# A quantised FFN: half-tile inverses of block sizes as a power on GpSimd instead of a reciprocal on VectorE

## The chip, the cores and the metric

The kernel runs on one core of one Trainium2 chip. The metric is the device time of the whole launch in microseconds, as the median of the runs. TensorE, VectorE, ScalarE and GpSimd are called PE, DVE, ACT and POOL in the rows, as the profile does.

## What is computed

A transformer block of two layers over 4096 tokens (16 x 256) of 256 features. The first layer adds a product with a context matrix that is picked per token, then a mixture of eight experts. The second adds cross attention, then the quantised FFN. Only that last part is touched by the change:

```python
def fake_quant_nvfp4(x, global_scale):
    xb = x.reshape(sh[:-1] + (sh[-1] // BLOCK, BLOCK))          # blocks of 16
    amax = jnp.max(jnp.abs(xb), axis=-1, keepdims=True)
    sc = jnp.clip(amax / FP4_MAX * global_scale, 0.0, FP8_MAX)
    sc8 = sc.astype(jnp.float8_e4m3fn).astype(jnp.float32)
    dq = sc8 / global_scale
    ...
    a = jnp.clip(jnp.abs(xb) / safe_dq, 0.0, FP4_MAX)
    q = jnp.sign(xb) * _FP4_VALS[jnp.digitize(a, _FP4_MIDS)]
    return (q * dq).reshape(sh)
...
gate_out = nvfp4_linear(x, gate_w, s_in[0])
up_out = nvfp4_linear(x, up_w, s_in[0])
hidden = jax.nn.silu(gate_out) * up_out
return nvfp4_linear(hidden, down_w, s_in_down[0])
```

Each block of 16 values is divided by its size, rounded to a 4-bit grid and multiplied by the size again. The division is done as a product with an inverse, and it is these inverses that the change moves.

## The kernel before

The earlier stages (context product, experts, attention) end at about 568 us of the profiled execution. After them comes the FFN, which is the stretch that matters here. Its 32 tiles of 128 tokens are taken four at a time, so there are eight groups, g = 0 to 7. Of a tile, `xq` holds the 256 quantised input features ("rows"), and `hq` the 1024 quantised inner values ("hidden"), two tiles to a buffer.

What VectorE does in one pass of `group(g, ...)`, in order:
- `rows_sizes` and `hidden_sizes` (L1862, L1864, L1891): block maxima of the rows of group g + 1 and of the inner tiles of group g, by halving;
- `block_scales` (L1868 to L1873): rounds the sizes to FP8 and makes `scb` (the scale to multiply by), `sc32` and the inverse `inv16`. The three live in the spare tile `ctxs`, so their rows read `ctxs<-ctxs`. Columns 0 to 63 belong to the rows (`rows_c`), 64 to 319 to the inner tiles, 128 for each pair of tiles (`pair_c`);
- `rows_scaled` (L1895) and `rows_quantised` (L1903, L1906, L1911): the rows times their inverses, clamped, rounded, times `scb`. The result `xq` lets TensorE transpose (L1439), ScalarE copy (L971) and TensorE run the gate and up matmuls (L1448, L1457) of the next tiles;
- `hidden_scaled(0)` (L1900), clamped, rounded, `hidden_quantised(0)` (L2165): the first pair of inner tiles, whose `hq` TensorE transposes (L1469) and multiplies with the down weights (L1480);
- `product` (L2173) four times: silu(gate) times up of the new tiles, from PSUM to `hh`. Between them stand `hidden_scaled(1)`, its clamp and rounding, `hidden_quantised(1)`, and `results` (L2180), which adds the down product to the residual.

ScalarE runs silu (L979), copies of `hh` to `wraw` (L987), absolute values (L991), the normalised rows (L787, L791, L792) and the copies of transposes (L971, L1008). Group 0 stands alone, groups 1 to 6 run in a hardware loop of three turns with two groups each, and group 7 has no rows to quantise and no new tiles. `st.link` makes an instruction's successor on VectorE wait for its end. GpSimd's work ends before the FFN: its last elementwise operation is in the attention stage, and between 600 us and the end it has no instruction.

Each engine takes its instructions in the written order, and semaphores join them: TensorE waits for `xq` and `hq` from VectorE, VectorE's first product waits for TensorE's up matmul, and ScalarE's fourth copy to `wraw` is what `hidden_sizes` of the next pass waits for.

Of the kernel before, what the change touches and what calls it, by code (L numbers as in the profile page):

```python
# [17 lines left out]
P = 128  # L18
# [44 lines left out]
def two_layers_kernel(nc, x, itok, ctxT, ctxO, mask, w_redT, wgT, W1, W2, b2,  # L63
# [46 lines left out]
    with es:  # L110
        def sb(name, shape, dt=F32, stack=es):
            return stack.enter_context(nc.sbuf_tensor(name, shape, dt))
# [4 lines left out]
        def sem2(name):  # L117
            return [sem(f"{name}{h}") for h in range(2)]
# [7 lines left out]
        ident = sb("ident", [P, P])  # L126
        identb = sb("identb", [P, P], BF16)
        ones = sb("ones", [P, P])
        before = sb("before", [P, P])
        iota_c = sb("iota_c", [P, P])  # L130
        iota_r = sb("iota_r", [P, 1])
# [250 lines left out]
        s_h, s_gs, s_nm2, s_x4 = sem("s_h"), sem("s_gs"), sem("s_nm2"), sem("s_x4")  # L382
        s_ax, s_ah = sem("s_ax"), sem("s_ah")
        s_out = sem2("s_out")
        N_CONST = 12

        def count1(g):
# [105 lines left out]
        def _(pool):  # L493
            st = Steps(pool, s_p)
            pool.iota(iota_c[:], pattern=[[1, P]], base=0, channel_multiplier=0,
                      allow_small_or_imprecise_dtypes=True).then_inc(s_const, 1)
            st.link(pool.memset(ones[:], 1.0))
            pool.affine_select(out=before[:], in_=ones[:], compare_op=ALU.is_gt, fill=0.0, base=0,
                               pattern=[[1, P]], channel_multiplier=-1).then_inc(s_const, 1)
            pool.iota(jslot[:], pattern=[[1, JS], [0, NB]], base=0, channel_multiplier=0,  # L500
# [150 lines left out]
            with pool.Else():  # L651
                pool.sem_inc(s_cv, 1)
                with pool.Fori(0, NB) as b:
                    pool.wait_ge(s_cv, b + 1)
                    pool.tensor_copy(cb[:], ctxs[:, bass.ds(b, 1), :, 0:S].rearrange("p o c s -> p (o c) s")).then_inc(s_cb, 1)
                pool.wait_ge(s_cv, NB + 1)
                weight_first()
                for k in range(1, SLOTS):
                    weight_scaled(k)


        @block.scalar
# [848 lines left out]
        def _(v):  # L1511
# [351 lines left out]
                    a, n = h, n // 2  # L1863
                steps.link(tt(out_.rearrange("p (t b) -> p t b", t=t), a[:, :, 0], a[:, :, 1], ALU.max))  # L1864

            def block_scales(c, steps):

                steps.link(ts(sc16[:, c], big[:, c], FP8_MAX * UNIT, FINE8 / UNIT * ABOVE, ALU.min, ALU.mult))  # L1868
                steps.link(ts(sc16[:, c].bitcast(I16), sc16[:, c].bitcast(I16), GRID8, GRID8, ALU.add, ALU.subtract))
                ts(scb[:, c], sc16[:, c], 1.0 / (FINE8 * FINE), None, ALU.mult)  # L1870
                steps.link(ts(sc32[:, c], sc16[:, c], INV / FINE8 / ABOVE, FP8_TINY * INV / ABOVE, ALU.mult, ALU.max))
                with nc.allow_low_precision(reason="scales of three significant bits"):
                    steps.link(v.reciprocal(inv16[:, c], sc32[:, c]))  # L1873

# [24 lines left out]
            def hidden_scaled(p, steps):  # L1899
                steps.put(tt(blocks(hf[:, pair[p]], 2), blocks(hb[:, pair[p]], 2), each_block(inv16[:, pair_c[p]], 2), ALU.mult))  # L1900
# [282 lines left out]
            def group(g, g0, later):  # L2183
# [1 line left out]
                t = g * 4 + 4  # L2185
                rows_sizes(g + 1, g0 + 1, st)
                hidden_sizes(g, st)
                block_scales(slice(0, NBX + NBH), st)
                rows_scaled(g0 + 1, st)
                rows_quantised(st)  # L2190
                hidden_scaled(0, st)
                st.need()
                clamped(hf[:, pair[0]], st)
# [4 lines left out]
                if later:  # L2198
                    results(g - 1, (0,))
                product(t, 0)  # L2200
                hidden_scaled(1, st)
                product(t + 1, 1)
                st.need()
# [17 lines left out]
                st.leave((NTILE // 4 - 2) // 2)  # L2221
            g = NTILE // 4 - 1
            hidden_sizes(g, st)
            block_scales(hid_c, st)
            for p in range(2):
                hidden_scaled(p, st)
                st.need()
                clamped(hf[:, pair[p]], st)
                rounded(hf[:, pair[p]], st)
                v.wait_ge(s_hT, g * 4 - 2 + 2 * p)  # L2230
                hidden_quantised(p)
                if p == 0:
                    results(g - 1)
# [71 lines left out]
```

## Time and profile before

| | |
|---|---|
| Median of 3 runs | 798.25 us (792.53 to 798.5) |
| The profiled execution, its own time | 796.59 us |
| Its span, first to last instruction | 794.9 us |
| Mean granted clock of TensorE | 0.89 of full speed |
| Busy: PE, PEld, DVE, ACT, POOL | 611.0, 482.3, 582.6, 409.2, 209.7 us |

The span and what lies around it differ by 1.7 us. PE busy time counts matmuls, PEld the loading of weights, which overlaps them. The shares are averages over stages with different limits. A chain of waits is read back from the last instruction, and each piece in it is either busy time of an engine or "issue", time for which the profile shows no wait.

### The profile page before, as it was taken

The numbers are of one execution on the slowest core, as the hardware profiler recorded it, in microseconds if no ns is written. First come the engines' busy times: TensorE is split into PE (matmuls) and PEld (weight loads), VectorE is DVE, ScalarE is ACT, GpSimd is POOL, SyncE is SP. The second block draws the span as 40 slices with busy tenths as digits, with TensorE's granted clock in tenths as the row PEclk, the third lists the DMA queues.
The fourth block names the chain that finished last, engine by engine and source line by source line (L and its number), as shares of the span: only waits on it lengthen the run. The fifth ranks groups of instructions, "written<-read, shape, count | busy, mean of one in ns | idle before, by whom it ended". The sixth has DMA issues, their size and how long they took to land.

```text
span 794.9 us, 14619 instructions
## 1 busy us (share of the span) xinstructions
PE 611.0 (77%) x4231; PEld 482.3 (61%) x4240; DVE 582.6 (73%) x1507; ACT 409.2 (51%) x785; POOL 209.7 (26%) x254
## 2 busy tenths in 40 slices
PE   5496776609999999768999999998545756666575
PEld 3384654409998989657888888887312433334334
DVE  6274656855556655768788888988468999989985
ACT  1341322103432344256566676755786779877672
POOL 5617363524645664510012222211000000000000
PEclk9698797958999999989999999999867778988977
DMA  8763242258565666060000000000000000000001
GB/s 322 228 201 117 71 135 75 97 188 334 193 195 174 199 199 241 28 213 1 1 0 0 0 0 0 0 2 1 3 0 1 14 14 27 26 13 26 13 28 53
DMA packets 35230, 68.22 MB, mean 86 GB/s; under 512 B 5405, under 2 KB 24238, under 8 KB 34160
## 3 DMA queue, kind: packets, MB, share of 16 engines
q1 hardware_dynamic: 28800, 53.25, 20.4%
q0 software_dynamic: 5520, 13.61, 5.0%
q10 hardware_dynamic: 864, 0.82, 0.3%
q8 instruction: 19, 0.31, 0.2%
q14 instruction: 27, 0.22, 0.1%
HBM read 53.62 MB, written 15.80 MB: 87 GB/s over the span
## 4 chain that ended last, share of the span: by engine, by line
PE 35%; DVE 20%; issue 15%; ACT 14%; DMA 6%; another core or an unknown queue 3%; SPq 3%; POOL 2%; DVEq 1%; ACTq 0%; POOLq 0%
PE bank L1283 5%; PE quad L1156 4%; PE quad L1108 4%; PE quad L1267 3%; PE bank L1480 3%; PE bank L1165 3%; PE bank L1298 3%; PE quad L1448 2%; PE quad L1457 2%; ACT ctxs L991 2%; DMA early<-in_W 2%; ACT hqT L1008 2%; PE quad L1258 2%; DMA x_after_ffn<-row,niU 2%
## 5 line engine op out<-in xcount | busy, mean ns | idle before, releaser
L740 ACT ACTIVATE hid<-quad,early 128x128 f32<-128x128 f32 x156 | 44.7, 369 | 84.9 <-PE quad L1156 82.8
L1156 PE MATMUL quad<-xts,early 128*128 128x128 f32 x624 | 75.0, 279 | 4.0 <-DMA early<-in_W 3.9
L1156 PEld LDWEIGHTS quad<-xts,early 128*128 128x128 f32 x624 | 73.1, 194 | 6.4 <-issue 4.6
L621 POOL TENSOR_TENSOR X<-fo,X 128x256 f32<-128x256 f32 (+1 forms) x32 | 21.9, 684 | 184.7 <-DVE fo L2025 184.7
L1165 PE MATMUL bank<-W2s,hid 128*128 x312 | 70.5, 379 | 0.0
L1480 PE MATMUL bank<-dT,hqT 128*128 128x256 bf16 x256 | 48.6, 360 | 27.4 <-ACT hqT L1008 27.4
L1283 PE MATMUL bank<-nVB,nPT 128*128 128x34 f32 x512 | 63.0, 279 | 0.0
L1165 PEld LDWEIGHTS bank<-W2s,hid 128*128 128x128 f32 x312 | 57.8, 190 | 7.1
L1283 PEld LDWEIGHTS bank<-nVB,nPT 128*128 128x128 f32 x512 | 59.6, 191 | 3.7
L2173 DVE SCALAR_TENSOR_TENSOR hh<-quad,gmx,sil 128x512 f32<-128x512 f32 x64 | 45.3, 747 | 15.1 <-PE quad L1457 8.2
L1480 PEld LDWEIGHTS bank<-dT,hqT 128*128 128x128 bf16 x256 | 31.6, 130 | 38.5 <-ACT hqT L1008 29.5
L574 POOL DMA_INDIRECT x_after_ffn<-row,niU x39 | 39.3, 1007 | 57.3 <-DVE row L1784 40.3
L1779 DVE SCALAR_TENSOR_TENSOR row<-bank,sco,row 128x256 f32<-128x256 f32 x39 | 18.5, 474 | 46.3 <-PE bank L1165 43.5
L540 POOL DMA_INDIRECT rows_by_expert<-row,pi x38 | 37.9, 997 | 51.6 <-DVE pi L1663 41.9
L838 ACT COPY nPT<-quad 128x1024 f32<-128x1024 f32 x32 | 32.5, 1016 | 36.5 <-PE quad L1267 33.2
L1108 PE MATMUL quad<-ctxs,hid 128*128 x160 | 45.3, 438 | 6.3 <-ACT hid L681 3.3
L979 ACT ACTIVATE sil<-quad,gmx 128x512 f32<-128x512 f32 x64 | 41.1, 690 | 14.9 <-PE quad L1448 11.1
L1448 PE MATMUL quad<-gT,xqT 128*128 128x512 bf16 x120 | 36.3, 426 | 12.6 <-ACT xqT L971 11.4
L1457 PE MATMUL quad<-uT,xqT 128*128 128x512 bf16 x128 | 38.8, 414 | 7.8 <-DVE hh L2173 7.1
L533 POOL DMA_INDIRECT xg<-in_x,idxu x38 | 37.2, 978 | 28.5 <-DVE lgt L1619 11.1
L2003 DVE TENSOR_TENSOR nS<-quad,maskS 128x1024 f32<-128x1024 f32 x32 | 39.1, 1220 | 6.5 <-PE quad L1258 6.5
L1108 PE MATMUL quad<-ctxs,xts 128*128 x144 | 38.9, 422 | 5.5 <-issue 4.2
(320 smaller groups left out, 1422.8 us busy)
## 6 DMA issues: line engine op xcount, KB each, us to landing
early<-in_W SPq DMA_DIRECT2D x39, 514.0 KB
row<-rows_by_expert SPq DMA_DIRECT2D x38, 134.0 KB
early<-in_ctxO SPq DMA_DIRECT2D x4, 1024.0 KB, 7.9
ctxs<-in_ctxT SPq DMA_DIRECT2D x4, 1024.0 KB
W2s<-in_W SPq DMA_DIRECT2D x8, 512.0 KB
out<-yo SPq DMA_DIRECT2D x16, 256.0 KB, 2.1
X<-x_after_ffn SPq DMA_DIRECT2D x7, 516.0 KB, 6.9
b2s<-in_b SPq DMA_DIRECT2D x1, 1024.0 KB
```

The lines of the kernel that those rows point to most:

```text
L574: pool.indirect_dma_start(x2_d, bass.IndirectOffsetOnAxis(ap=niU[:, h, u:u + 1], axis=0), row[h][:, u, 0:XW], None, bounds_check=NT - 1, o ...
L740: ins = act.activation(hid[:, u, c * P:(c + 1) * P], bank[2 + u][:, c * P:(c + 1) * P], ACT.Gelu, bias=W1r[:, k, DC * H2 + c:DC * H2 + c + 1])
L979: act.activation(sil[:, u % 2, k * 512:(k + 1) * 512], bank[2 + k][:], ACT.Silu, scale=gmx[:, 8:9]).then_inc(s_sil, 1)
L1108: ins = pe.matmul(quad[:, u, 0:CW], xz[g % 2][:, u, z, c, :], ctxs[:, bass.ds(ex, 1), c, :].rearrange("p o s -> p (o s)"), start=z + c == ...
L1156: ins = pe.matmul(bank[2 + u][:, n * P:(n + 1) * P], W1r[:, m % RING, c * H2 + n * P:c * H2 + (n + 1) * P], xt[:, u, c, :], start=c == 0, ...
L1165: ins = pe.matmul(bank[6 + u % 2][:, 0:D], hid[:, u, c * P:(c + 1) * P], W2s[:, bass.ds(ex, 1), c, :].rearrange("p o s -> p (o s)"), start ...
L1283: ins = pe.matmul(bank[7][:, n * 2 * VW:(n + 1) * 2 * VW], nPT[q][:, k, c * P:(c + 1) * P], nVB[h][:, n, :], start=True, stop=True)
L1448: ins = pe.matmul(bank[2 + k][:], xqT[:, u, c, :], gT[:, c, k * 512:(k + 1) * 512], start=c == 0, stop=c == DC - 1)
L1457: ins = pe.matmul(bank[4 + k][:], xqT[:, u, c, :], uT[:, c, k * 512:(k + 1) * 512], start=c == 0, stop=c == DC - 1)
L1480: ins = pe.matmul(bank[(1, 7)[u // 2]][:, (u % 2) * D:(u % 2 + 1) * D], hqT[:, u % 2, c, :], dT[:, c, :], start=c == 0, stop=c == FT - 1)
L2003: tt(nS[q][:].rearrange("p (k m) s -> p k m s", k=4), scored.rearrange("p k (m s) -> p k m s", m=4), maskS[:, q, S - KW:S].unsqueeze(1).un ...
L2173: v.scalar_tensor_tensor(hh[u // 2][:, o:o + 512], bank[4 + k][:], gmx[:, 11:12], sil[:, u % 2, k * 512:(k + 1) * 512], ALU.mult, ALU.mult ...
```

## The change

A constant tile `negs` of minus ones is made on GpSimd at the start. Two semaphores are new: `s_sch` (sizes ready, from VectorE) and `s_inv` (inverses ready, from GpSimd). In every group VectorE takes the reciprocal of the rows' 64 columns alone, and GpSimd raises the 256 columns of the inner tiles to the power -1, 128 columns (one pair of tiles) in each of two operations. In the last group VectorE keeps the first pair (128 columns) and GpSimd makes the second. `hidden_scaled` waits for its pair. Inside `block_scales` the making of `scb` now stands behind that of `sc32`.

```diff
@@ GpSimd, at the start and behind its other work
+            st.link(pool.memset(negs[:], -1.0))
...
+            def hidden_inverses(p):
+                c = slice(NBX + p * NBH // 2, NBX + (p + 1) * NBH // 2)
+                with nc.allow_low_precision(reason="scales of three significant bits"):
+                    pool.tensor_tensor(inv16[:, c], sc32[:, c], negs[:, 0:NBH // 2], ALU.pow).then_inc(s_inv, 1)
+
+            with pool.Fori(0, NTILE // 4 - 1) as g:
+                pool.wait_ge(s_sch, g + 1)
+                for p in range(2):
+                    hidden_inverses(p)
+            pool.wait_ge(s_sch, NTILE // 4)
+            hidden_inverses(1)
@@ VectorE
-            def block_scales(c, steps):
+            def block_scales(c, steps, own=None):
...
-                ts(scb[:, c], sc16[:, c], 1.0 / (FINE8 * FINE), None, ALU.mult)
                 steps.link(ts(sc32[:, c], sc16[:, c], INV / FINE8 / ABOVE, FP8_TINY * INV / ABOVE, ALU.mult, ALU.max))
+                ins = ts(scb[:, c], sc16[:, c], 1.0 / (FINE8 * FINE), None, ALU.mult)
+                if own is not None:
+                    ins.then_inc(s_sch, 1)
+                    c = own
...
-                block_scales(slice(0, NBX + NBH), st)
+                block_scales(slice(0, NBX + NBH), st, own=rows_c)
                 rows_scaled(g0 + 1, st)
                 rows_quantised(st)
+                v.wait_ge(s_inv, g * 2 + 1)
                 hidden_scaled(0, st)
...
                 product(t, 0)
+                v.wait_ge(s_inv, g * 2 + 2)
                 hidden_scaled(1, st)
...
-            block_scales(hid_c, st)
+            block_scales(hid_c, st, own=pair_c[0])
             for p in range(2):
+                if p:
+                    v.wait_ge(s_inv, g * 2 + 1)
                 hidden_scaled(p, st)
```

On VectorE, in the middle of a group, before. The names in a row are tiles, `ctxs` being the spare tile that holds sizes, scales and inverses; L56 is a register step of the loop.

```order
L1869 TENSOR_SCALAR ctxs<-ctxs 128x320 [waits s_v]
L56 REGISTER_ALU
L1870 TENSOR_SCALAR ctxs<-ctxs 128x320 [waits s_v]
L1871 TENSOR_SCALAR ctxs<-ctxs 128x320
L56 REGISTER_ALU
L1873 RECIPROCAL ctxs<-ctxs 128x320 [waits s_v]
```

The same place of VectorE in the changed kernel:

```order
L1884 TENSOR_SCALAR ctxs<-ctxs 128x320 [waits s_v]
L56 REGISTER_ALU
L1885 TENSOR_SCALAR ctxs<-ctxs 128x320 [waits s_v]
L56 REGISTER_ALU
L1886 TENSOR_SCALAR ctxs<-ctxs 128x320 [waits s_v]
L1891 RECIPROCAL ctxs<-ctxs 128x64
```

The reciprocal has shrunk from 320 to 64 columns, and it follows the making of `scb` (now L1886) instead of that of `sc32`.

On VectorE, the end of the rows and the first pair of inner tiles in the changed kernel; before, the same rows stood there without the wait on `s_inv` and its own step (L2209).

```order
L1929 TENSOR_TENSOR xq<-ctxs 128x1024 [waits s_v]
L2209 ISA
L1918 TENSOR_TENSOR hf<-wraw,ctxs 128x2048 [waits s_inv]
L56 REGISTER_ALU
L1921 TENSOR_SCALAR hf<-hf 128x2048 [waits s_v]
```

On GpSimd, the end of the program in the changed kernel; before, it ended with the branch of L651, the first of these rows.

```order
L654 UNCONDITIONAL_BRANCH
L669 UNCONDITIONAL_BRANCH
L669 ISA
L667 TENSOR_TENSOR ctxs<-ctxs,negs 128x128 [waits s_sch]
L667 TENSOR_TENSOR ctxs<-ctxs,negs 128x128
L669 REGISTER_ALU
L669 COMPARE_AND_BRANCH
L667 TENSOR_TENSOR ctxs<-ctxs,negs 128x128 [waits s_sch]
```

The two operations of a group stand back to back, with no wait between them.

## Rows read from the trace of the kernel before

**Rows 1.** Busy time of each engine by stretch; columns as the first row names them.
```profile
core 0: us, PE busy (x) PEld busy (x) DVE busy (x) ACT busy (x) POOL busy (x), PEclk, DMA share, GB/s
650.00:700.00 50.00, 31.72 (x203) 18.42 (x203) 46.12 (x71) 39.77 (x52) 0.00 (x0) 0.88 0.06 21
```

**Rows 2.** Chain of waits in order of time, inside the loop: start us, us, what.
```profile
673.30 0.92 ACT hqT L1008
...
675.11 3.19 PE bank L1480 x16
678.30 0.46 PE bank L1439 x8
```

**Rows 3.** The same chain in groups 0, 6 and 7.
```profile
594.98 2.17 DVE ctxs L1873
...
748.10 2.17 DVE ctxs L1873
...
751.94 0.70 DVE xq L1911
...
752.69 0.78 PE bank L1439 x8
...
773.86 1.76 DVE ctxs L1873
```

**Rows 4.** VectorE in order of time, groups 1 to 5: start, us, operation [idle before].
```profile
630.48 1.41 DVE L2173 SCALAR_TENSOR_TENSOR hh<-quad,gmx,sil 128x512 f32<-128x512 f32 x2 [0.53 <-PE quad L1457]
...
645.99 2.15 DVE L1873 RECIPROCAL ctxs<-ctxs 128x320 f16<-128x320 f32 x1
...
649.83 0.69 DVE L1911 TENSOR_TENSOR xq<-ctxs 128x1024 bf16<-128x1024 f16 x1
...
656.42 1.41 DVE L2173 SCALAR_TENSOR_TENSOR hh<-quad,gmx,sil 128x512 f32<-128x512 f32 x2 [1.28 <-PE quad L1457]
...
681.53 1.41 DVE L2173 SCALAR_TENSOR_TENSOR hh<-quad,gmx,sil 128x512 f32<-128x512 f32 x2 [0.45 <-PE quad L1457]
...
707.47 1.41 DVE L2173 SCALAR_TENSOR_TENSOR hh<-quad,gmx,sil 128x512 f32<-128x512 f32 x2 [1.28 <-PE quad L1457]
...
732.59 1.41 DVE L2173 SCALAR_TENSOR_TENSOR hh<-quad,gmx,sil 128x512 f32<-128x512 f32 x2 [0.47 <-PE quad L1457]
```

**Rows 5.** VectorE from 600 us, by line and shape: busy us, mean ns.
```profile
L2173 DVE SCALAR_TENSOR_TENSOR hh<-quad,gmx,sil 128x512 f32<-128x512 f32 x56 | 39.6, 747 | 7.2 <-PE quad L1457 5.7 <-DVE hf L1906 1.3
...
L1873 DVE RECIPROCAL ctxs<-ctxs 128x320 f16<-128x320 f32 x6 | 12.9, 2154 | 0.2
...
L1895 DVE TENSOR_TENSOR ctxs<-ctxs 128x1024 f16<-128x1024 bf16 x6 | 4.2, 693 | 0.2
...
L1903 DVE TENSOR_SCALAR ctxs<-ctxs 128x1024 f16<-128x1024 f16 x6 | 2.6, 427 | 0.2
...
L1873 DVE RECIPROCAL ctxs<-ctxs 128x256 f16<-128x256 f32 x1 | 1.8, 1753 | 0.0
```

**Rows 6.** VectorE in the expert stage, in order of time, with GpSimd idle.
```profile
192.81 0.35 DVE L1750 RECIPROCAL den<-den 128x32 f32<-128x32 f32 x1
193.20 0.19 DVE L1751 TENSOR_TENSOR num<-num,den 128x32 f32<-128x32 f32 x1
```

**Rows 7.** Timeline of VectorE, then GpSimd, at a hand-over in the attention stage.
```profile
368.20 0.36 DVE L2025 TENSOR_TENSOR fo<-bank,boS 128x256 f32<-128x256 f32 x1
...
368.75 0.64 POOL L621 TENSOR_TENSOR X<-fo,X 128x256 f32<-128x256 f32 x1 [23.52 <-DVE fo L2025]
```

**Rows 8.** GpSimd over the whole span, by line and shape: busy us, mean ns.
```profile
L563 POOL TENSOR_TENSOR xts<-b2s,sco 128x256 f32<-128x256 f32 x40 | 24.5, 613 | 27.4 <-issue 24.2
L568 POOL TENSOR_TENSOR row<-xts,row 128x1024 f32<-128x1024 f32 x10 | 23.6, 2362 | 1.8 <-POOL xts L563 1.8
```

**Rows 9.** Timeline, a VectorE operation with two SBUF inputs beside GpSimd's L568.
```profile
184.14 2.36 POOL L568 TENSOR_TENSOR row<-xts,row 128x1024 f32<-128x1024 f32 x1 [0.18 <-POOL xts L563]
184.61 0.19 DVE L1734 TENSOR_REDUCE lmx<-row 128x4 f32<-128x32 f32 x1 [4.42 <-DMA row<-rows_by_expert]
184.83 1.72 DVE L1735 TENSOR_TENSOR dl<-row,lmx 128x32 f32<-128x32 f32 x1
```

**Rows 10.** Timeline at the start: VectorE beside two fills of GpSimd, back to back.
```profile
4.76 1.80 POOL L525 MEMSET hid<- 128x2048 f32 x1
6.51 1.95 POOL L526 MEMSET xts<- 128x2048 f32 x1
...
4.99 1.72 DVE L1536 TENSOR_SCALAR wredT_s<-wredT_s,wmean 16x256 f32<-16x256 f32 x1
```

## Prediction: what the change does to the time

> **What bounds the kernel now.** I read the stages first. In the 50 us from 650 to 700 VectorE is busy for 46.12 us, ScalarE for 39.77, TensorE for 31.72 and GpSimd not at all [rows 1]. That reads as if VectorE sets the pace and GpSimd is free help. The chain of waits says otherwise. Inside the loop it runs from a ScalarE copy of a transpose (673.30) through the down matmuls (675.11, 3.19 us) straight into the transposes of `xq` at 678.30 [rows 2]: TensorE takes `xq` when it has finished the down product, not when VectorE has made it. So the reciprocal is off the chain in groups 1 to 5, and VectorE waits for TensorE before its first product: 0.53, 1.28, 0.45, 1.28 and 0.47 us [rows 4], 4.01 us over the five groups. In groups 0, 6 and 7 the chain does hold the reciprocal (594.98, 748.10 and 773.86), and in group 6 TensorE starts on `xq` 0.05 us after its end [rows 3]. What VectorE saves can count in three places, and what it loses counts in all eight.
>
> **What is saved.** The reciprocal takes 2154 ns for 320 columns and 1753 for 256 [rows 5], that is 401 ns for 64 columns, 6.27 ns each, and 148 ns that do not scale. A third shape fits: 32 columns give 349 by this, and the row has 0.35 [rows 6]. Then 64 columns take 0.55 us and 128 take 0.95. The saving is 1.60 us in each of seven groups and 0.80 in the last, 12.0 us of VectorE's work. On the chain lie groups 0 and 6 (3.2 us) and group 7 (0.8): **4.0 us at most**. The other five 1.60 only lengthen waits that are there already. The moved `scb` costs nothing: the same operations stand in another order. The fill of `negs` is one more small operation on GpSimd, at the start; I take it as nothing, since the chain's end is set elsewhere, and its bound is a few tenths.
>
> **What is added.** Two operations on GpSimd per group, one in the last: 15. No power stands in the trace. From below it can't beat GpSimd's plain arithmetic: 613 ns for 256 columns and 2362 for 1024 [rows 8], 2.28 ns a column, so 0.32 us for 128. From above no row bounds it. For a middle I take VectorE's own inverse as a measure: 6.27 ns against about 1.17 for an ordinary pass ((747 - 148) / 512 [rows 5]) is 5.4 passes. On GpSimd 5.4 passes are 12.2 ns a column, 1.6 us for 128. A power with any exponent needs a logarithm and an exponential, so I put about twice that at the top, 3.2 us. I take **T = 2.5 us**, an estimate, and keep 0.32 and twice my value, 5 us, for the range.
>
> If that ran freely beside VectorE it would be hidden. I count from r, the start of the reciprocal. GpSimd begins 0.19 us after the operation that releases it (368.20 + 0.36 to 368.75 [rows 7]); the release, the end of `scb`, comes 0.08 us after r. So the first power runs from r + 0.27 to r + 2.8. VectorE would reach `hidden_scaled(0)` at about r + 2.85: it does so at r + 4.45 now (`xq` starts 3.84 after r and takes 0.69 [rows 4]), less 1.60. The cover is just enough.
>
> **But do they run freely?** The trace speaks against it. While GpSimd's L568 runs from 184.14 to 186.50, VectorE's subtraction of 32 columns, which reads two SBUF tiles, starts at 184.83 and takes 1.72 us, to 186.55 [rows 9]. The same shape takes 0.19 with GpSimd idle [rows 6]. The reduction at 184.61, with one input, takes its normal 0.19 [rows 9]. A scaling with one input is held too, but not every kind: at 4.99 one takes 1.72 us and ends 0.15 after GpSimd's first fill, and the second fill, of the same size, is 0.15 us longer than the first (1.95 against 1.80) [rows 10], as if VectorE had slipped in between the two. I read that as one gate that both engines pass by turns, one whole instruction at a time.
>
> The Trainium skill says this outright (SBUF — State Buffer, "Who interferes with whom"): VectorE and GpSimd share a pair of ports, and whichever instruction starts first holds it to its end if VectorE's has two SBUF inputs or runs in a two-port mode. The trace agrees in both rows. By that rule the sum below is +18.3 us; with the ports free it would be -4.0.
>
> Behind the short reciprocal stand exactly such operations: `rows_scaled` with two SBUF inputs (693 ns), then the clamp and the rounding of 16-bit values (427 each), then `xq` (693) [rows 5]. The reciprocal ends at r + 0.55, after the first power has begun. So I expect turns: power 1 until r + 0.27 + T; `rows_scaled`, 0.69; power 2, which waits at the gate, another T; then clamp, rounding and `xq`, 0.46 + 0.46 + 0.69. `xq` ends at r + 2.57 + 2T, where it now ends at r + 4.53 [rows 4]. The delay is **D = 2T - 1.96**, 3.04 us at T = 2.5. Behind it on VectorE stand the first pair of inner tiles and the products, for which silu and the up matmuls wait.
>
> **The sum.**
> - Groups 1 to 5: each loses D less the wait that VectorE had, 5 x 3.04 - 4.01 = +11.2 us. TensorE has slack for `xq` too, but a product that VectorE reaches late is late all the same.
> - Groups 0 and 6, no cover at the chain: 2 x 3.04 = +6.1.
> - Group 7 has one power; `hidden_scaled(0)`, with two SBUF inputs, waits for it until 0.27 + 2.5 after r, where it now follows the reciprocal's 1.75 [rows 5] by 0.04: +1.0.
> - Waits on `s_inv` for VectorE: none. Power 1 is done before `rows_scaled`, power 2 before the clamp.
>
> Together +18.3 us. In terms of T it is 15 T - 19.2 while D is over 1.28. From the profiled execution's 796.6 us this gives 814.9, and the median of the runs is 1.7 us above that execution, inside the runs' own spread. I say **815**. Longer waits of TensorE could lower its granted clock (0.88 in this stretch [rows 1]) and add to it; I leave that out.
>
> **The rivals.**
> - *The power is quick* (turns are taken, but T is under 1.8 us). At T = 1.8 the sum is +8, at 1.1 it is zero, at the floor of 0.32 groups 0 and 6 gain 1.3 us each and group 7 its 0.8, 3.4 in all: 793 to 804. For it: arithmetic on GpSimd costs only 2.28 ns a column. Against: that is one pass, and a power is many.
> - *No turns* (the power computes long and reads seldom, so VectorE gets through). Then up to T = 2.5 the whole 4.0 us come: 792.6, faster by 0.5%. Against it stand rows 9, where the reader held the gate almost to its end.
> - *The power is slow*, over 5 us. The formula gives +56 at 5 and +131 at 10: over 852. No row speaks for or against it.
> - *The other side:* all 12.0 us come, 784.6, faster by 1.5%. It takes no turns and a chain that runs through VectorE in every group, as its busy share suggests. It decides once VectorE's waits of 0.45 to 1.28 us [rows 4] are not real slack but echoes of its own lateness. The chain in rows 2 speaks against it.
>
> **How the numbers follow.** Forecast (turns, T from 1.8 to 5): 0.46, 804 to 852. Quick: 0.24. No turns: 0.12. Slow: 0.15. Other side: 0.03. A difference of 1%, 8 us, is about what this measurement can tell from no change. Slower by more is forecast and slow, 0.61; within 1% is quick and no turns, 0.36; faster is 0.03. The range 793 to 850 leaves out nearly all of the slow case, the other side and the edge of no turns, about 0.2. Both signs lie in it; the forecast's own range is 804 to 850.
>
> **What would show it.** In the changed profile: 15 powers on GpSimd and their duration T; reciprocals of 0.55 us; `rows_scaled` and the clamp with durations of about T in place of 0.69 and 0.43, their ends just behind the ends of powers. If these stay at 0.69 and 0.43, no turns are taken. A wait of `hidden_scaled(0)` for GpSimd would mean the same with a long T. In groups 1 to 5 VectorE's wait before the first product should be gone, and TensorE's wait for `xq` should appear. The forecast is wrong first of all if T is wrong: each microsecond moves it by 15.

## The result, and the profile after

The changed kernel takes **1028.6 us** in the median (ten runs, 1022.1 to 1034.1) against 798.3 for the kernel before (ten runs, 791.6 to 801.1): a ratio of 1.291, with a 95% interval from 1.286 to 1.295. The forecast was 815 with a range to 850. The side was right, the size was off by more than a factor of ten. Each ratio in this document compares the fast runs of two kernels that were taken side by side, so it need not be the quotient of the medians given beside it.

Of the page, these rows carry the story. The first is each engine's busy time over the span; the second heads the costliest groups (busy us, mean ns of one, idle before and what ended it).

```profile
PE 633.6 (62%) x4231; PEld 490.2 (48%) x4240; DVE 570.9 (56%) x1507; ACT 413.4 (40%) x785; POOL 521.5 (51%) x270
...
L667 POOL TENSOR_TENSOR ctxs<-ctxs,negs 128x128 f16<-128x128 f32 x15 | 311.4, 20775 | 136.2 <-DVE ctxs L1886 136.2
...
L1918 DVE TENSOR_TENSOR hf<-wraw,ctxs 128x2048 f16<-128x2048 bf16 x16 | 21.3, 1333 | 243.2 <-POOL ctxs L667 243.2
```

One power of 128 columns takes 20.78 us, where the prediction put 2.5. No engine of the five is near full. The waits from 600 us on (engine, what it does, on whom: us in total, times, longest) name the one that counts:

```profile
DVE hf L1918 <- POOL ctxs L667: 243.2, 15, 18.1
...
PE quad L1472 <- DVE hh L2191: 213.2, 14, 19.0
ACT wraw L1002 <- DVE hh L2191: 210.2, 14, 18.7
```

L1918 is `hidden_scaled`, the first operation that reads the inverses. It stands at `s_inv` 15 times, once for each power, for 16.2 us on average. TensorE and ScalarE wait for what VectorE has queued behind it: the products `hh` (L2191), without which no bank comes free. Busy time in a stretch of the loop, where [rows 1] had VectorE at 46.12 of 50 us and TensorE at 31.72:

```profile
core 0: us, PE busy (x) PEld busy (x) DVE busy (x) ACT busy (x) POOL busy (x), PEclk, DMA share, GB/s
650.00:700.00 50.00, 15.01 (x79) 7.44 (x77) 15.85 (x24) 14.13 (x18) 38.96 (x2) 0.70 0.03 11
```

VectorE in order of time in one group (start, us, operation, idle before), to be set beside [rows 4]:

```profile
647.12 0.24 DVE L1886 TENSOR_SCALAR ctxs<-ctxs 128x320 bf16<-128x320 f16 x1
647.28 0.54 DVE L1891 RECIPROCAL ctxs<-ctxs 128x64 f16<-128x64 f32 x1
647.86 0.69 DVE L1913 TENSOR_TENSOR ctxs<-ctxs 128x1024 f16<-128x1024 bf16 x1
648.59 0.43 DVE L1921 TENSOR_SCALAR ctxs<-ctxs 128x1024 f16<-128x1024 f16 x1
649.05 0.43 DVE L1924 TENSOR_SCALAR ctxs<-ctxs 128x1024 int16<-128x1024 int16 x1
649.51 0.69 DVE L1929 TENSOR_TENSOR xq<-ctxs 128x1024 bf16<-128x1024 f16 x1
668.25 1.47 DVE L1918 TENSOR_TENSOR hf<-wraw,ctxs 128x2048 f16<-128x2048 bf16 x1 [18.05 <-POOL ctxs L667]
...
688.99 1.23 DVE L1918 TENSOR_TENSOR hf<-wraw,ctxs 128x2048 f16<-128x2048 bf16 x1 [14.47 <-POOL ctxs L667]
```

and GpSimd's timeline beside it:

```profile
590.34 41.58 POOL L667 TENSOR_TENSOR ctxs<-ctxs,negs 128x128 f16<-128x128 f32 x2 [27.65 <-DVE ctxs L1886]
647.45 41.51 POOL L667 TENSOR_TENSOR ctxs<-ctxs,negs 128x128 f16<-128x128 f32 x2 [15.52 <-DVE ctxs L1886]
```

Two things are to be seen. The whole row part runs at its old speed inside the first power: 0.69, 0.43, 0.43, 0.69. And the loop has become a ring of two members: two powers, 41.5 us, and then the 15.5 us that pass from the second `hidden_scaled` to the next `block_scales`, 1.1 to 1.8 of them a wait of VectorE for ScalarE's copy to `wraw`. The period, from one `xq` to the next, is 57.0 us on average in place of 25.5. The sum: six such periods lose 6 x 31.5 = 189 us; from the end of the last `xq` to the end it is 88.3 us instead of 42.2, which is 46 more (three powers are waited for there); from the first product to the first `xq` 1.6 are saved. That is +234 over the stretch from the first product to the end, 216.9 before and 450.5 after. The spans differ by 228.8, because the stages ahead of this stretch were 4.8 us shorter in this execution. They vary like that between executions of any kernel here, so the experiments below are also compared by this stretch alone ("the FFN stretch").

### The profile page after: what moved, and what is told of

The parts are those of the page before. It is cut to its first block, busy times and chain, and to the rows that moved or that the text cites. A ratio compares the mean times of both kernels' runs of the same rounds, so it can differ in the third digit from the quotient of the medians.

```text
span 1023.7 us, 14669 instructions
## 1 busy us (share of the span) xinstructions
PE 633.6 (62%) x4231; PEld 490.2 (48%) x4240; DVE 570.9 (56%) x1507; ACT 413.4 (40%) x785; POOL 521.5 (51%) x270
## 4 chain that ended last, share of the span: by engine, by line
issue 38%; PE 25%; POOL 15%; DVE 10%; DMA 4%; SPq 3%; POOLq 2%; ACT 2%; DVEq 0%
POOL ctxs L667 14%; PE quad L1171 4%; PE bank L1298 4%; PE quad L1123 3%; PE bank L1180 3%; POOLq L110 2%; PE quad L1282 2%; PE bank L1313 2%; DMA ctxs<-in_ctxT 1%; PE bank L1256 1%; PE quad L1273 1%; DVE nS L2021 1%; DVE nM L2026 1%; SPq L406 1%; DMA early<-in_W 1%
## 5 line engine op out<-in xcount | busy, mean ns | idle before, releaser
L667 POOL TENSOR_TENSOR ctxs<-ctxs,negs 128x128 f16<-128x128 f32 x15 | 311.4, 20775 | 136.2 <-DVE ctxs L1886 136.2
L1472 PE MATMUL quad<-uT,xqT 128*128 128x512 bf16 x128 | 50.8, 540 | 213.2 <-DVE hh L2191 213.2
L1918 DVE TENSOR_TENSOR hf<-wraw,ctxs 128x2048 f16<-128x2048 bf16 x16 | 21.3, 1333 | 243.2 <-POOL ctxs L667 243.2
L1472 PEld LDWEIGHTS quad<-uT,xqT 128*128 128x128 bf16 x128 | 14.0, 120 | 245.2 <-DVE hh L2191 233.9
L1002 ACT COPY wraw<-hh 128x1024 bf16<-128x1024 bf16 x32 | 33.3, 1041 | 210.2 <-DVE hh L2191 210.2
L1463 PE MATMUL quad<-gT,xqT 128*128 128x512 bf16 x120 | 45.9, 519 | 12.3 <-ACT xqT L986 11.3
L536 POOL DMA_INDIRECT xg<-in_x,idxu x38 | 37.2, 980 | 27.5 <-DVE lgt L1634 11.8
L2191 DVE SCALAR_TENSOR_TENSOR hh<-quad,gmx,sil 128x512 f32<-128x512 f32 x64 | 45.3, 746 | 9.3 <-ACT sil L994 5.2
```

Of the source, the lines that this page charges most:

```text
L667: pool.tensor_tensor(inv16[:, c], sc32[:, c], negs[:, 0:NBH // 2], ALU.pow).then_inc(s_inv, 1)
L1463: ins = pe.matmul(bank[2 + k][:], xqT[:, u, c, :], gT[:, c, k * 512:(k + 1) * 512], start=c == 0, stop=c == DC - 1)
L1472: ins = pe.matmul(bank[4 + k][:], xqT[:, u, c, :], uT[:, c, k * 512:(k + 1) * 512], start=c == 0, stop=c == DC - 1)
L2191: v.scalar_tensor_tensor(hh[u // 2][:, o:o + 512], bank[4 + k][:], gmx[:, 11:12], sil[:, u % 2, k * 512:(k + 1) * 512], ALU.mult, ALU.mult ...
```

## Experiments

The theory after the result has three parts: the power costs what its length says, by the column; it does not hold VectorE, which simply waits for its result; and the 12 us saved on VectorE are a matter of their own, hidden under this. The rival is the prediction's: both engines take turns at a shared gate, and part of the loss is that.

### What a power costs (e1_cost)

The kernel before, with a series of operations on GpSimd on a constant tile, started with the FFN, that nobody waits for.

```diff
+            pool.wait_ge(s_cdone, 3)
+            st.link(pool.memset(vals, 3.0))
...
+                st.link(pool.tensor_tensor(outh[:, 0:16], vals[:, 0:16], negs[:, 0:16], ALU.pow))
...
+                st.link(pool.tensor_tensor(outf[:, 0:128], vals[:, 0:128], negs[:, 0:128], ALU.pow))
+                st.link(pool.tensor_tensor(outf[:, 0:128], vals[:, 0:128], ones[:, 0:128], ALU.pow))
+                st.link(pool.tensor_tensor(outh[:, 0:128], vals[:, 0:128], negs[:, 0:128], ALU.mult))
```

> The kernel before, with operations on constants added on GpSimd in the FFN stretch, where it has nothing else to do: powers of 16, 32, 64 and 128 columns to fp16, of 128 to fp32, 128 with exponent +1, and products of 128 columns to fp16 and fp32. Theory 1 (a loop over columns): 2.6, 5.2, 10.4 and 20.8 us, 162 ns a column, the same for either output type and exponent; the products 0.3 to 0.4 us. Rival (a fixed cost, such as fetching the routine, and a cheap loop): 16 columns cost nearly as much as 128, or the first power alone is long. If the exponent +1 is quick, the routine takes cheap paths for easy arguments.

GpSimd's timeline; L668 to L671 are 16, 32, 64 and 128 columns to 16 bits, L672 is to 32 bits, L673 has the exponent +1, L674 is a product:

```profile
573.35 2.95 POOL L668 TENSOR_TENSOR room<-room,negs 128x16 f16<-128x16 f32 x1
576.38 5.43 POOL L669 TENSOR_TENSOR room<-room,negs 128x32 f16<-128x32 f32 x1
581.88 10.55 POOL L670 TENSOR_TENSOR room<-room,negs 128x64 f16<-128x64 f32 x1
592.51 21.24 POOL L671 TENSOR_TENSOR room<-room,negs 128x128 f16<-128x128 f32 x1
613.83 20.77 POOL L672 TENSOR_TENSOR room<-room,negs 128x128 f32<-128x128 f32 x1
634.67 20.77 POOL L673 TENSOR_TENSOR room<-room,ones 128x128 f32<-128x128 f32 x1
655.52 0.46 POOL L674 TENSOR_TENSOR room<-room,negs 128x128 f16<-128x128 f32 x1
```

From 64 to 128 columns it is (20.77 - 10.55) / 64 = 0.160 us a column, and about 0.34 us besides. The exponent +1 and the output's type change nothing (the one that took 21.24 is the same shape that takes 20.77 in the changed kernel, there on real values); the product of the same shape takes 0.46, a 45th. The FFN stretch was 216.8 us, as before, with 82 us of powers beside it: the first sign that they hold nothing up. The one time, 797.3 us against a median of 793.5 of the kernel before, says no more than that.

### A power that nobody waits for (e2_pow_alone)

The kernel before, whole, and one power of 128 constant columns for each group, released where the change releases its own. The moved `scb` is in it.

```diff
+            with pool.Fori(0, NTILE // 4) as g:
+                pool.wait_ge(s_sch, g + 1)
...
+                    pool.tensor_tensor(room[:, 128:192].bitcast(F16), vals, negs[:, 0:128], ALU.pow).then_inc(s_inv, 1)
+                pool.wait_ge(s_inv, g + 1)
```

> VectorE makes all inverses itself, as before, and waits for nothing of GpSimd. Beside it GpSimd raises 128 constant columns to the power -1 once in each group, into a tile that nobody reads, released at the same place as in the changed kernel. So it shows what the running power does to VectorE by itself. Theory 1 (the power keeps the shared ports only while it reads its inputs, a few tenths of a us): the power takes 20.8 us, VectorE's operations keep their lengths (0.69, 0.43, 1.22) but for about 0.3 us once a group, and the time is that of the kernel before, 796 to 800 us. Theory 2 (the power holds the ports over its length, and the changed kernel's VectorE was merely waiting on a semaphore for most of it): operations with two SBUF inputs or in 16-bit single-input form take up to 20 us, and the time rises by 15 us a group or more, over 900.

803.3 us, ratio 1.013 (1.005 to 1.020), where 796 to 800 was expected. The periods are 25.1 to 25.9, as before. VectorE by line and shape from 590 us: `hidden_scaled`, the row part's scaling, and `xq`:

```profile
L1914 DVE TENSOR_TENSOR hf<-wraw,ctxs 128x2048 f16<-128x2048 bf16 x16 | 19.5, 1217 | 0.0
...
L1925 DVE TENSOR_TENSOR xq<-ctxs 128x1024 bf16<-128x1024 f16 x7 | 4.9, 693 | 0.2
L1909 DVE TENSOR_TENSOR ctxs<-ctxs 128x1024 f16<-128x1024 bf16 x7 | 4.8, 692 | 0.2
```

With GpSimd in a power for 20.8 of every 25.5 us, not one of VectorE's shapes became longer by more than 0.02 us in the mean. What the FFN stretch lost it lost at its very end, as its chain of waits shows in its last two steps (start us, us, what):

```profile
770.03 1.24 DVE ctxs L1874
773.96 20.77 POOL room L670
```

The chain ends on the eighth power, at 794.7, and no longer on an output: the last `yo` had started at 789.33 and taken 0.75 us. The program waits for its last engine. From the last operation's end to the end of the span it is 7.0 us (801.7 less 794.7), against 2.8 in the kernel before (794.9 less 792.1, the end of its last `yo`); what fills these 4 us more after a GpSimd operation was not looked into. From the end of the last `xq` to the end it is 49.1 us against 42.2. The FFN stretch grew by 4.4 us to 221.3 and not by those 6.9, since the first `xq` stood 1.8 us earlier in this execution and the periods were a little shorter. The other 2.4 us of this execution's longer span lie ahead of the FFN.

### A product in its place (e3_mult_alone)

The same edit with six products of 512 columns a group instead of the power, to see whether turns exist at all.

```diff
+                    for k in range(6):
+                        pool.tensor_tensor(room[:, 128:384].bitcast(F16).rearrange("p (a b) -> p a b", a=4),
+                                           vals.unsqueeze(1).broadcast_to([P, 4, 128]),
+                                           negs[:, 0:128].unsqueeze(1).broadcast_to([P, 4, 128]), ALU.mult).then_inc(s_inv, 1)
```

> The same kernel with another operation on GpSimd: in place of one power, six products of 512 columns with two SBUF inputs, one behind the other (about 1.2 us each, 8 us a group), into a tile that nobody reads. Theory 1 (an operation holds VectorE for as long as it reads, and a product reads to its end): VectorE's first operations behind the reciprocal take up to 1.2 us longer each, in turns with the products, 2 to 5 us a group; of that 0.5 to 1.3 us a group is hidden in groups 1 to 5, so the time is 5 to 25 us over the kernel before. Theory 2 (16-bit operations of VectorE are never held by GpSimd, the trace of before having shown it for fp32 alone): no operation is longer and the time is 796 to 800 us.

822.2 us, ratio 1.040 (1.034 to 1.047), a little over the 5 to 25 us expected; FFN stretch 242.9, periods 28.9 to 29.2. VectorE in order of time, while GpSimd works its six products off from 652.73 on for 8.76 us:

```profile
652.57 2.15 DVE L1890 RECIPROCAL ctxs<-ctxs 128x320 f16<-128x320 f32 x1
654.75 1.14 DVE L1912 TENSOR_TENSOR ctxs<-ctxs 128x1024 f16<-128x1024 bf16 x1
655.92 1.38 DVE L1920 TENSOR_SCALAR ctxs<-ctxs 128x1024 f16<-128x1024 f16 x1
657.33 1.37 DVE L1923 TENSOR_SCALAR ctxs<-ctxs 128x1024 int16<-128x1024 int16 x1
658.74 1.63 DVE L1928 TENSOR_TENSOR xq<-ctxs 128x1024 bf16<-128x1024 f16 x1
660.29 2.28 DVE L1917 TENSOR_TENSOR hf<-wraw,ctxs 128x2048 f16<-128x2048 bf16 x1
```

Five operations that take 0.69, 0.43, 0.43, 0.69 and 1.22 us alone take 7.80 together instead of 3.46. One GpSimd product lasts 1.43 us, and 0.95 of it are added to each rounding; the reciprocal with its one input is not held (2.15). The turns that the prediction read from [rows 9] are real for products. Here 8.8 us of products a group cost the kernel more than 20.8 us of power do (26.0 us of the FFN stretch against 4.4).

### The saving alone (e4_saving_alone)

The changed kernel's `block_scales`, with 64 and 128 columns, and no power and no wait. The inner tiles' inverses are set to one ahead of the FFN, so that part of the computation is left out. Against the kernel before:

```diff
-                block_scales(slice(0, NBX + NBH), st)
+                block_scales(slice(0, NBX + NBH), st, own=rows_c)
...
-            block_scales(hid_c, st)
+            block_scales(hid_c, st, own=pair_c[0])
...
+            st.link(v.memset(inv16[:, hid_c], 1.0))
```

> VectorE takes the reciprocal of the rows' 64 columns alone, and nobody makes those of the inner tiles: their inverses are set to one, once, ahead of the FFN. It leaves that part of the computation out. It is the changed kernel with a GpSimd that costs nothing, so it shows what the saving of 1.60 us of VectorE's time in each group is worth. Theory 1 (the chain runs through TensorE and ScalarE in groups 1 to 5): only groups 0, 6 and 7 give, 3 to 4 us in all, ratio 0.995. Rival (VectorE sets the pace in every group): 12 us, ratio 0.985.

786.8 us, ratio 0.992 (0.988 to 0.996). The FFN stretch is 205.0, **11.9 us shorter**: as much as the 12.0, not 4.0. The periods are 23.7, 23.8, 23.8, 24.8, 23.8 and 25.9. The first five, which are those of groups 1 to 5, make 119.9 us against 128.0 before: 8.1 us where the prediction counted none. Group 0 gives the 1.6 that it foresaw; group 6 and what follows the last `xq` together give 2.3 of 2.4.

The time of the whole launch supports less than this. Its interval is 3 to 9.5 us, which holds the 4.0 and not the 12.0, and the trace is that of the shortest of twelve executions (776.1 us). What speaks for the trace is e5_pow16 below: there an execution of ordinary length (781.9, median 782.4) has the same stretch and a whole-time interval that reaches 12 us. No execution of the kernel before near its shortest (785.9) was traced, so how much of the 8.1 us such an execution has by itself is open.

VectorE had only waited 0.45 to 1.28 us a group [rows 4] for TensorE, and TensorE now comes sooner. TensorE's timeline shows how: eight or sixteen down matmuls (L1483) at the end of two of this kernel's groups.

```profile
685.27 1.04 PE L1483 MATMUL bank<-dT,hqT 128*128 128x256 bf16 x8
686.54 1.05 PE L1483 MATMUL bank<-dT,hqT 128*128 128x256 bf16 x8 [0.23 <-ACT hqT L1011]
...
709.48 3.62 PE L1483 MATMUL bank<-dT,hqT 128*128 128x256 bf16 x16
```

and the busy times of just those stretches, with the granted clock behind GpSimd's column:

```profile
685.00:687.80 2.80, 2.57 (x31) 2.13 (x29) 2.73 (x4) 1.01 (x1) 0.00 (x0) 1.00 0.00 0
709.30:713.30 4.00, 4.00 (x24) 3.00 (x23) 3.79 (x5) 1.01 (x1) 0.00 (x0) 0.50 0.00 0
```

Sixteen matmuls in 2.1 us of work at the clock's upper level (2.4 GHz), 3.62 at the lower (1.2 GHz). In the kernel before, the same stretch at the end of three groups (the next two have 0.50 and 0.53):

```profile
623.80:627.40 3.60, 3.60 (x26) 2.76 (x25) 3.46 (x6) 1.01 (x1) 0.00 (x0) 0.59 0.00 0
649.00:653.00 4.00, 4.00 (x25) 3.00 (x23) 3.86 (x6) 1.01 (x1) 0.00 (x0) 0.50 0.00 0
674.90:678.10 3.20, 3.20 (x18) 2.33 (x17) 3.10 (x5) 1.01 (x1) 0.00 (x0) 0.53 0.00 0
```

So the 3.19 us of down product in [rows 2], which the prediction took as a fixed thing that hides the reciprocal, are that product at nearly half clock. ScalarE's copies show what it does to the period: the third `hqT` copy of a group and its `xqT` copy, in the kernel before and in this one.

```profile
647.27 1.00 ACT L1008 COPY hqT<-bank 128x1024 bf16<-128x1024 bf16 x1
...
653.66 1.01 ACT L971 COPY xqT<-bank 128x1024 bf16<-128x1024 bf16 x1 [3.25 <-PE bank L1439]
```

```profile
635.13 1.00 ACT L1011 COPY hqT<-bank 128x1024 bf16<-128x1024 bf16 x1
...
639.45 1.01 ACT L974 COPY xqT<-bank 128x1024 bf16<-128x1024 bf16 x1 [1.58 <-PE bank L1442]
```

From the end of the one to the start of the other it is 3.3 us at the upper level and 5.4 at the lower; in the kernel before it is 4.6 and 5.4 by turns, in this one 3.3 in three of the five loop groups, 4.3 and 5.4 in the others. The rest of the period is 20.4 to 20.6 us in all ten of these groups. So in both kernels the ring through ScalarE and TensorE sets the pace in the loop, as the prediction read it, and what changed is the clock inside it. VectorE's own work of a period was 24.66 us (25.94 less its wait of 1.28, or 25.11 less 0.45); 1.60 less are 23.06, and the ring takes 23.8 at the upper level, a length that it never had in the kernel before.

### The whole change with short powers (e5_pow16, e6_pow64)

The changed kernel with powers of 16 and of 64 columns in place of 128; all waits stand. The other 112 or 64 columns of each pair keep an inverse of one that is written ahead of the FFN, so that part of the computation is left out. For 16 columns:

```diff
-                c = slice(NBX + p * NBH // 2, NBX + (p + 1) * NBH // 2)
+                c = slice(NBX + p * NBH // 2, NBX + p * NBH // 2 + 16)
...
-                    pool.tensor_tensor(inv16[:, c], sc32[:, c], negs[:, 0:NBH // 2], ALU.pow).then_inc(s_inv, 1)
+                    pool.tensor_tensor(inv16[:, c], sc32[:, c], negs[:, 0:16], ALU.pow).then_inc(s_inv, 1)
```

> The changed kernel with powers of 16 columns in place of 128, which by theory 1 take 2.6 us, the length that the prediction had put in. The other 112 columns of each pair get no inverse (they keep a one that is written ahead of the FFN): that part of the computation is left out. Theory 1 (GpSimd's power is free of VectorE but for its start): the first pair's wait is 0 to 0.3 us and the time is near that of the saving alone, ratio 0.99 to 1.00, xq every 23.8 to 24.9 us. Rival (turns, as predicted): about 18 us over the kernel before, ratio 1.02. If a power has a fixed cost near 20 us, the time is that of the changed kernel, ratio 1.29.

> The same with 64 of the 128 columns, 10.4 us by theory 1; the rest is left out as there. In the changed kernel a group takes 57.1 us, which is two powers of 20.8 and 15.5 us of VectorE's and others' work that runs while GpSimd waits. By theory 1 a group takes 2 x 10.4 + 15.5 = 36.3 us against 25.5 before: seven groups more by 10.8 and a tail near the old one, 70 to 85 us over the kernel before, ratio 1.09 to 1.11. Rival (the powers' share is not additive, since part of them is hidden at this length): 30 us a group or less, ratio under 1.06.

With 16 columns, T is 2.90 us, close to the 2.5 of the prediction. The time is 782.4 us, ratio **0.988** (0.982 to 0.994), and the FFN stretch 205.1: the same 11.8 us as with no power at all. The waits from 590 us on:

```profile
POOL ctxs L667 <- DVE ctxs L1886: 156.0, 8, 27.6
...
DVE hf L1918 <- POOL ctxs L667: 1.3, 7, 0.2
```

and VectorE where it reaches the wait, with the first power running from 639.59 to 642.5:

```profile
640.00 0.69 DVE L1913 TENSOR_TENSOR ctxs<-ctxs 128x1024 f16<-128x1024 bf16 x1
640.73 0.43 DVE L1921 TENSOR_SCALAR ctxs<-ctxs 128x1024 f16<-128x1024 f16 x1
641.19 0.43 DVE L1924 TENSOR_SCALAR ctxs<-ctxs 128x1024 int16<-128x1024 int16 x1
641.65 0.69 DVE L1929 TENSOR_TENSOR xq<-ctxs 128x1024 bf16<-128x1024 f16 x1
642.52 1.23 DVE L1918 TENSOR_TENSOR hf<-wraw,ctxs 128x2048 f16<-128x2048 bf16 x1 [0.18 <-POOL ctxs L667]
```

This is the test of the prediction near its own T. Its sum is +18 us at 2.5 and +24 at 2.9; the run is some 10 us *faster*. The cover that it counted (r + 2.85) fits to 0.2 us, and is all that is needed, since nothing is held.

With 64 columns T is 10.55 and the time 876.3, ratio 1.101 (1.092 to 1.111). The waits from 590 us on:

```profile
DVE hf L1918 <- POOL ctxs L667: 90.8, 15, 7.9
```

The periods are 36.6 to 36.9, which is 2 x 10.55 + 15.5, as 57.0 is 2 x 20.77 + 15.5. So each us of T costs 2.0 us a period between 64 and 128 columns, one for each of the two powers, with the same rest of 15.5. At 16 columns the line (21.3) is under the ring of 23.8 and does not count. By estimate from these numbers the line meets the old period of 25.5 at T = 5.0 us, some 29 columns.

### The order alone (e7_reorder)

No GpSimd: the reciprocal of the 64 row columns stays in its place, that of the 256 inner ones goes behind the row part.

```diff
-                block_scales(slice(0, NBX + NBH), st)
+                block_scales(slice(0, NBX + NBH), st, own=rows_c)
                 rows_scaled(g0 + 1, st)
                 rows_quantised(st)
...
+                    st.link(v.reciprocal(inv16[:, hid_c], sc32[:, hid_c]))
```

> Built on the kernel before, GpSimd left out: VectorE takes the reciprocal of the rows' 64 columns first, quantises the rows, and only then takes that of the inner tiles' 256 columns (0.55 and 1.75 us in place of 2.15). It makes the rows ready 1.6 us earlier and VectorE's work 0.15 us longer. Theory 1 (chain as read from the trace of before): group 0 gains about 1 us, group 6 about 0.1, groups 1 to 5 nothing, so 0 to 1.5 us, no change that can be measured. Rival (the rows' readiness sets the pace everywhere): 1.6 us in each of seven groups, 11 us.

792.4 us, ratio 0.999 (0.995 to 1.003): no difference that this measurement can tell. By the FFN stretch 6.3 us came (210.6, periods 24.5 to 25.1), although VectorE has 0.15 us more to do. It hardly waits any more: in two of the five loop groups 24.66 + 0.15 is the period, in the others the ring with 4.2 or 4.6 us in its clocked part. The trace is that of one of the shortest of twelve executions (785.6), and since the two measures disagree, the time of this version stays open between nothing and 6 us. From the start of the last `xq` to the end alone it is 39.9 to 44.3 us over the traces in which GpSimd does not hold it (43.0 before, 44.3 here, the longest), so two stretches are to be compared with a doubt of about 2 us.

### VectorE later than before (e8_longer)

The inner reciprocals are made twice, 1.77 us more on VectorE in seven groups. If its waits of 0.45 to 1.28 us were echoes of its own lateness, all of it must come out.

```diff
                 block_scales(slice(0, NBX + NBH), st)
...
+                    st.link(v.reciprocal(inv16[:, hid_c], sc32[:, hid_c]))
```

> The kernel before with the inner tiles' 256 reciprocals made twice in each of groups 0 to 6, 1.77 us more of VectorE's time at the place where the change saves 1.60. Theory 1 (VectorE's waits of 0.45 to 1.28 us in groups 1 to 5 are real slack, VectorE's own floor is about 24.6 us a group): 26.4 us a group against 25.1 and 25.9, 0.5 to 1.3 more, with 1.8 in groups 0 and 6: 7 to 9 us in all, ratio 1.01. Rival (the waits are echoes of VectorE's own lateness): 1.77 in each of seven groups, 12.4 us, ratio 1.016.

803.2 us, ratio 1.011 (1.004 to 1.018), which holds both the 7 to 9 us expected and the rival's 12.4; FFN stretch +5.5 where 7 x 1.77 = 12.4 were added (+7.5 up to the last `xq`, and 2.0 less behind it, where nothing was added). The periods decide it: but for the first (26.9) they are 26.3 to 26.6, which is VectorE's 24.66 and 1.77, less 0.1, and 0.4 to 1.2 over the old ones, not 1.77. VectorE in order of time:

```profile
659.91 1.40 DVE L2173 SCALAR_TENSOR_TENSOR hh<-quad,gmx,sil 128x512 f32<-128x512 f32 x2
...
665.30 1.41 DVE L2173 SCALAR_TENSOR_TENSOR hh<-quad,gmx,sil 128x512 f32<-128x512 f32 x2 [0.21 <-DVE hf L1906]
```

The wait for TensorE before the first product is gone. So the waits were true slack against being later, as [rows 4] were read, and at the same time no floor against being earlier (e4_saving_alone).

### A split that fits (e9_part)

From the changed kernel, sized by 0.160 us a column: VectorE makes 200 of the 256 inner inverses behind the row part, GpSimd the last 56 (in the last group 32), and only the second `hidden_scaled` of a group waits.

```diff
-                for p in range(2):
-                    hidden_inverses(p)
+                hidden_inverses(56)
...
-                v.wait_ge(s_inv, g * 2 + 1)
...
+                    st.link(v.reciprocal(inv16[:, NBX:NBX + NBH - 56], sc32[:, NBX:NBX + NBH - 56]))
                 hidden_scaled(0, st)
...
-                v.wait_ge(s_inv, g * 2 + 2)
+                v.wait_ge(s_inv, g + 1)
                 hidden_scaled(1, st)
```

> A full version that should beat both kernels, if any of this does. VectorE takes the rows' 64 reciprocals, quantises the rows, then takes 200 of the inner tiles' 256; GpSimd raises the last 56 columns to the power -1, 0.34 + 56 x 0.160 = 9.3 us, which are needed only for the second pair, some 10 us after the sizes (32 columns in the last group, 5.5 us). VectorE's work is 0.2 us shorter a group than before and the rows are ready 1.6 us earlier. If the power stays hidden and does not slow VectorE: 24.5 us a group against 25.5, 4 to 7 us less in the FFN stretch, ratio 0.990 to 0.997. If the second pair waits for it, VectorE shows a wait there and the time is that of the kernel before or more.

788.0 us, ratio **0.993** (0.988 to 0.997) to the kernel before, computing all of it: by the interval lower than the kernel before, by 0.7%, less than the 1% that the prediction took for about the least that this measurement can tell. GpSimd's timeline, a power of 56 columns in 9.29 us:

```profile
641.63 9.29 POOL L667 TENSOR_TENSOR ctxs<-ctxs,negs 128x56 f16<-128x56 f32 x1 [15.11 <-DVE ctxs L1885]
```

No wait of `hidden_scaled` for GpSimd is left among the fifteen longest waits. But the FFN stretch is 210.5, against 210.6 of e7_reorder without GpSimd. The 0.35 us a group that 56 columns save VectorE are there where VectorE sets the pace (two periods of 24.40 against 24.75); the others follow the ring and TensorE's clock, up to 25.9. What is gained can be the order's alone; e7_reorder and this ran beside different runs of the kernel before, and their intervals (0.995 to 1.003, 0.988 to 0.997) overlap.

## Why the prediction was wrong, by its own steps

**T = 2.5 us: wrong by a factor of eight.** "On GpSimd 5.4 passes are 12.2 ns a column" carried the ratio of an inverse to a plain pass on VectorE over to a power on GpSimd, for which no row spoke; "I put about twice that at the top" had no row under it either. It measured 162 ns a column, 71 times GpSimd's plain pass. The range's upper end of 5 us came from doubling the own value, not from a row, and so bounded nothing. This step alone made the size: with the measured T even the wrong formula (15 T - 19.2) gives +292 us, with the right one it is 6 x (2 T + 15.5 - 25.5) = 189 and 45 at the ends.

**"Do they run freely?": wrong for this operation.** Turns were read from an addition on GpSimd beside a subtraction [rows 9] and carried over to a power. For products they hold (e3_mult_alone). The power lets VectorE through: all its shapes kept their length (e2_pow_alone), and in the changed kernel one of the two `hidden_scaled` of a loop group takes 1.47 us in place of 1.22, where it starts together with the second power. A quarter of a microsecond at a power's start is all. The prediction's rival *no turns* named the mechanism ("computes long and reads seldom") and got 0.12. The Trainium skill (SBUF — State Buffer, "Who interferes with whom") gives the shared pair to whoever issues first for the whole instruction. The trace of e3_mult_alone agrees for products; for a power the measurement decides otherwise, 0.25 of 20.8 us.

**"Waits on `s_inv` for VectorE: none": wrong, and this is where the time went.** It followed from T. 15 waits, 243.2 us. The signs listed for it did appear: `rows_scaled` and the clamp at 0.69 and 0.43, and a wait of `hidden_scaled(0)` for GpSimd, which by its own list mean no turns and a long T. The rival *slow* had the right half of that (T) with the wrong mechanism; the case that came, slow and no turns, was in none of them.

**"4.0 us at most": wrong by the traces.** The shorter reciprocals were worth 11.9 us of the FFN stretch (e4_saving_alone) and 11.8 (e5_pow16). The term that failed is "The other five 1.60 only lengthen waits that are there already": groups 1 to 5 gave 8.1 us in each of the two. The chain of waits was read correctly, but it tells who was last, not that this one stays as late when the others come sooner. The down product of 3.19 us was a product at 0.53 of the clock, and at the end of half of the groups it was shorter in the kernels whose rows were ready earlier. Whole times leave more room, 3 to 9.5 us and 4.7 to 14 us. *The other side*, all 12.0 us and 784.6, had a chance of 0.03; at T = 2.9 it is near what happened (782.4). Its stated condition, that the waits are echoes of VectorE's lateness, was false (e8_longer); the gain came by another way.

**Right:** the shape's price on VectorE (0.55 and 0.95 us forecast from [rows 5], 545 and 947 ns measured), the hand-over and the cover of 2.85 us, whose rest of 0.18 us e5_pow16 shows, `negs` and the moved `scb` at nothing (e2_pow_alone has both, with the old periods). The side, slower, was right by luck, since a wrong mechanism reached it. The lower clock that it left out came (0.70 against 0.88 from 650 to 700 us); what it costs lies inside the 15.5 us and was not separated.

**Open:** why TensorE is granted the upper level at the end of some groups and the lower at the end of others. In the kernel before it was 0.50 to 0.59 at the end of all five loop groups. The 3.3 us between the copies that go with 1.00 stand at the end of none of the 15 loop groups of the kernel before, e1_cost and e2_pow_alone, and of ten of the 20 of e4_saving_alone, e5_pow16 (three each), e7_reorder and e9_part (two each). These four have the rows ready 1.6 us earlier in common, and not less work on VectorE, which has 0.15 us more in e7_reorder. What sets the level off was not isolated.

## What to carry to other kernels

An operation that stands nowhere in the trace has no upper bound until it has run: time it alone, in three widths, before planning a cover for it, and write the plan as a period (here 2 T + 15.5 against 25.5), from which the largest T that pays can be read. An engine that idles is free only for work that it does well; here 45 products cost what one power does. And a wait of an engine in a tight loop is slack against lateness, not proof that being earlier is worth nothing, above all where the work it waits for runs at a lowered clock.

## What the runs showed of the hardware that was not expected

- A power on GpSimd takes 0.160 us a column of 128 partitions and 0.34 us besides (2.95, 5.43, 10.55 and 20.77 us for 16, 32, 64 and 128 columns), the same for the exponents -1 and +1 and for 16- and 32-bit output; a product of 128 columns takes 0.46.
- It runs for 20.8 us beside VectorE's operations with two SBUF inputs and costs them at most 0.25 us, where products of 1.43 us add 0.45 to 1.06 us to each.
- VectorE's reciprocal with one input ran at full speed beside GpSimd's products (2.15 us).
- Work on GpSimd that nobody waits for still ends the program if it ends last (e2_pow_alone: its last power ended at 794.7 us, the last output operation at 790.1).
- With VectorE 1.60 us shorter a group, the last down products of three of five groups ran at the upper clock, 2.1 us for sixteen instead of 3.2 to 3.6, and with them the period was up to 2.1 us shorter, more than was taken away.
